# Sorting by source spread over the first sums by its turns, x1 updates in pairs, four message groups in the dense pass

### Which function is being tuned?

```python
x = _layernorm(x + (1 + eps) * x + segment_sum(relu(x[src] + edge_attr_48), dst))
# layer 1: sums of x[src] * rsqrt(out_deg)[src] by dst, then a 48 x 48 product and relu
x = _layernorm(x + relu(where(in_deg > 0, agg, x) @ W1.T + b1))
# layer 2: sums of norm * x[dst] by src, then a product and relu
x = _layernorm(x + relu(agg @ W2.T + b2))
# layer 3: gates from an MLP over edge_attr_40 (silu), cosine cutoff, sums by src
x = _layernorm(x + _layernorm(x + agg / tot) * gamma + beta)
```

### What does the change do?

The pieces of the sort are cut at its turns: two after the group of index 1, one after each other group, from index 0 on. The updates of x1 take two blocks at a time (the last one alone), the second in the buffer DU[1], and signal both at the end; ScalarE's staging between them is laid out anew. Four message groups, instead of three, stand in the second dense pass, one of them a pair earlier, and the ones in the MLP are spread again.

```diff
--- before.py
+++ after.py
@@ -30,10 +30,9 @@
 AHEAD = 4
 REC_PAIRS, SRC_PAIRS, LAST_PAIRS = 6, (2, 3, 4, 5), 4
 SORT_P = EP // SORT_C
-GROUPS, QUOTA = -(-CE // 8), 9
-SORTING = {c: 1 if c == 3 else 2 for c in range(3, 14)}
-EARLY = {11: 0, 12: 1, 13: 2}
-MESSAGES = {24 * (c - 2) // 11: c for c in range(3, 14)}
+GROUPS = -(-CE // 8)
+EARLY = {10: 0, 11: 1, 12: 2, 13: 3}
+MESSAGES = {24 * (c - 3) // 10: c for c in range(4, 14)}
 SKIP = float(1 << 20)
 HALF_NODES = NP // 2
 UP, DOWN = 256 - HALF_NODES, 65536 + 256 + HALF_NODES - 1
@@ -675,9 +674,9 @@
                 act.wait_ge(own.sem, own.now())
                 act.sem_inc(S["rows_ready"], 1)
 
-            STAGED = {0: (0, 1), 3: (2, 3), 6: (4, 5)}
-            for i in range(NBLK):
-                norm([(0, su[:, :, :])])
+            STAGED = {0: (0, 1), 2: (2,), 4: (3,), 6: (4, 5)}
+            for i in range(0, NBLK, 2):
+                norm([(0, su[:, :, :])] + pair[1:] if i + 1 < NBLK else [(0, su[:, :, :])])
                 for c in STAGED.get(i, ()):
                     to_stage1(c)
 
@@ -1288,9 +1287,9 @@
 
             ordering = sort(own, ask, answered, pos2)
 
-            def sort_on():
-                for _ in range(QUOTA):
-                    if next(ordering, "end") in ("turn", "end"):
+            def sort_to_turn():
+                for step in ordering:
+                    if step == "turn":
                         break
 
             dve.wait_ge(S["ea48"], 16)
@@ -1308,8 +1307,8 @@
                 one(scan(0))
                 dve.sem_inc(S["xs_free"], 1)
                 one(V.tensor_copy(M[:, cols, :], sums[:, 0, :, 1:H + 1].rearrange("p d c -> p c d")))
-                for _ in range(SORTING.get(i, 0)):
-                    sort_on()
+                for _ in range(2 if i == 1 else 1):
+                    sort_to_turn()
             for _ in ordering:
                 pass
             dve.sem_inc(S["srt_ready"], 1)
@@ -1334,10 +1333,10 @@
                 if with_counts:
                     one(V.scalar_tensor_tensor(cnt[:, :], pre[:, :], carry[:, D:D + 1], cnt[:, :], ALU.mult, ALU.add))
 
-            def carried(cols, mask=pre, n=R):
-
-                one(V.tensor_tensor(su[:, :, :], along(mask[:, cols]), down(shift), ALU.mult))
-                one(V.tensor_tensor(M[:, cols, :], M[:, cols, :], su[:, :, :], ALU.add))
+            def carried(cols, mask=pre, n=R, work=su):
+
+                one(V.tensor_tensor(work[:, :, :], along(mask[:, cols]), down(shift), ALU.mult))
+                one(V.tensor_tensor(M[:, cols, :], M[:, cols, :], work[:, :, :], ALU.add))
 
             mean, inverse, shift = mu, srs, carry[:, 0:D]
 
@@ -1399,14 +1398,18 @@
                         st[h].n += 32
                     dve.sem_inc(S["out_ready"], 2)
 
-            for i in range(NBLK):
-                cols = bass.ds(i * R, R)
-                carried(cols)
-                for c in (2 * i, 2 * i + 1):
-                    dve.wait_ge(rows_in[c].sem, rows_in[c].up(H))
-                one(V.scalar_tensor_tensor(su[:, :, :], XS[:, cols, :], c2e[:, 0:1], M[:, cols, :], ALU.mult, ALU.add))
-                norm([(0, su[:, :, :], su[:, :, :], XS[:, cols, :])])
-                dve.sem_inc(S["rows_new"], 1)
+            for i in range(0, NBLK, 2):
+                units = []
+                for h in range(min(2, NBLK - i)):
+                    cols, work = bass.ds((i + h) * R, R), (su, DU[1])[h]
+                    carried(cols, work=work)
+                    for c in (2 * (i + h), 2 * (i + h) + 1):
+                        dve.wait_ge(rows_in[c].sem, rows_in[c].up(H))
+                    one(V.scalar_tensor_tensor(work[:, :, :], XS[:, cols, :], c2e[:, 0:1], M[:, cols, :],
+                                               ALU.mult, ALU.add))
+                    units.append((h, work[:, :, :], work[:, :, :], XS[:, cols, :]))
+                norm(units)
+                dve.sem_inc(S["rows_new"], len(units))
 
             def taken(h, x):
```

### What does the profiler show before the change?

The page is one execution under the profiler, slowest core; times in us unless marked ns, Lnnn a source line. Parts: engine busy times, 40 slices in busy tenths (PEclk is TensorE's granted clock), DMA queues, the critical chain, the costliest instruction groups (busy, mean ns, idle before and its releaser), DMA issues.

```text
span 3051.2 us, 12809 instructions
## 1 busy us (share of the span) xinstructions
PE 591.0 (19%) x2848; PEld 485.2 (16%) x2848; DVE 1927.5 (63%) x2735; ACT 631.3 (21%) x1121; POOL 1856.7 (61%) x1768
## 2 busy tenths in 40 slices
PE   2530000000016676555323100000430000000000
PEld 0210000000015675444323100000330000000000
DVE  2586321389856777645534735998349999948872
ACT  1640000012113333211111101222112223221110
POOL 4237777730375772566277767777556676574776
PEclk8775555555556655666655555555555555555555
DMA  3038511278403443322490093443122223110000
GB/s 118 7 109 315 172 21 21 78 278 312 157 26 111 144 145 116 77 57 57 37 61 16 12 76 101 135 144 121 50 60 72 86 69 103 58 41 9 17 16 15
DMA packets 158468, 276.21 MB, mean 91 GB/s; under 512 B 88601, under 2 KB 113507, under 8 KB 158259
## 3 DMA queue, kind: packets, MB, share of 16 engines
q1 hardware_dynamic: 96675, 206.39, 23.7%
q0 software_dynamic: 56448, 44.23, 8.5%
q10 hardware_dynamic: 5264, 24.74, 2.3%
HBM read 142.41 MB, written 138.17 MB: 92 GB/s over the span
## 4 chain that ended last, share of the span: by engine, by line
DVE 36%; POOL 19%; issue 15%; another core or an unknown queue 11%; ACT 7%; PE 6%; DMA 4%; SPq 1%; ACTq 0%; DVEq 0%; POOLq 0%
POOL out L511 7%; POOL x_table L511 5%; POOL XD L474 4%; DVE du L1350 4%; DVE var L1356 3%; POOL ring L459 2%; POOL x_with_degree L511 2%; DVE do L1367 2%; PE psT L887 2%; DVE mu L1347 2%; DVE sumb L1275 2%; DVE psS L1347 2%; DVE sq L1480 2%; ACT GX L652 2%
## 5 line engine op out<-in xcount | busy, mean ns | idle before, releaser
L511 POOL DMA_INDIRECT x_with_degree<-sumb,put x196 | 218.5, 1115 | 248.7 <-ACTq L676 190.0
L596 ACT ACTIVATE sq<-du 128x1344 f32<-128x1344 f32 x126 | 165.2, 1321 | 761.0 <-issue 387.0
L474 POOL DMA_INDIRECT XD<-in_xaux,srcI x196 | 203.8, 1040 | 180.4 <-DVEq L1257 94.0
L459 POOL DMA_INDIRECT ring<-x_with_degree,srcI x196 | 208.7, 1065 | 152.7 <-DVEq L1427 93.0
L511 POOL DMA_INDIRECT x_table<-sumb,put x196 | 211.5, 1079 | 145.0 <-ACT sumb L623 72.5
L459 POOL DMA_INDIRECT ring<-h_by_src,zs x196 | 213.4, 1089 | 105.6 <-issue 64.7
L459 POOL DMA_INDIRECT ring<-x_table,srcI x196 | 198.5, 1013 | 119.3 <-issue 63.6
L511 POOL DMA_INDIRECT out<-sumb,put x196 | 202.5, 1033 | 94.8 <-issue 60.8
L459 POOL DMA_INDIRECT ring<-edge_records,dstI x196 | 201.9, 1030 | 79.3 <-issue 57.6
L474 POOL DMA_INDIRECT XD<-xa_table,dstI x196 | 197.9, 1009 | 60.0 <-issue 60.0
L870 PE MATMUL psG<-ident,tail 128*49 128x128 f32 x10 | 4.5, 447 | 949.1 <-DVEq L1049 872.0
(11 more groups left out here) (318 smaller groups left out, 2891.5 us busy)
## 6 DMA issues: line engine op xcount, KB each, us to landing
din<-in_xaux SPq DMA_DIRECT2D x56, 728.0 KB
xa_table<-din SPq DMA_DIRECT2D x28, 728.0 KB
x_table<-GX SPq DMA_DIRECT2D x28, 686.0 KB
x_with_degree<-GX SPq DMA_DIRECT2D x28, 686.0 KB
din<-x_table SPq DMA_DIRECT2D x28, 686.0 KB
x_table<-do SPq DMA_DIRECT2D x28, 672.0 KB
din<-x_table SPq DMA_DIRECT2D x28, 672.0 KB
out<-do SPq DMA_DIRECT2D x28, 672.0 KB
```

What stands on the lines that cost most here:

```text
L459: pool.indirect_dma_start(ring[:, h, t, 0:w], None, table, bass.IndirectOffsetOnAxis(ap=of[:, c * H + t:c * H + t + 1], axis=0), **skip).t ...
L474: pool.indirect_dma_start(XD[:, t, 0:w], None, table, bass.IndirectOffsetOnAxis(ap=of[:, t:t + 1], axis=0)).then_inc(rows[c].sem, rows[c]. ...
L511: pool.indirect_dma_start(table, bass.IndirectOffsetOnAxis(ap=put[:, c * H + t:c * H + t + 1], axis=0), rows_of[:, h, t, :], None, bounds_ ...
L596: nc.scalar.activation(sq[:, h, :, :], u, ACT.Square).then_inc(S["squared"], 1)
```

### How long did it take before?

| what | value |
|---|---|
| median of three runs | 3037.47 us |
| profiled execution, its own time | 3053.06 us |
| its span | 3051.2 us |
| granted TensorE clock, mean | 0.548 |
| VectorE busy | 1927.5 us (63%) |
| GpSimd busy | 1856.7 us (61%) |
| ScalarE busy | 631.3 us (21%) |
| TensorE busy | 591.0 us (19%) |

### Faster or slower?

Change in run time: +2.5%.

The kernel after took 3124.14 us, the median of ten runs, beside 3049.26 us for ten runs of the kernel before: a ratio of 1.0248, interval 1.0207 to 1.0288, slower by 2.5%. The ratio leaves out one slow run of each kernel, 3567.04 us after and 3088.45 us before. The profiled execution of after took 3142.3 us.

The account below looks back on a forecast made before the run. Time was taken to follow VectorE's program order: first sums, sort, dense pass, updates, second dense pass. From 3037, 89 gained through sort and dense pass, 12 lost by the late scatter, zero for the fourth message group: 2960 us, range 2925 to 2998.

Parts of the forecast that it names:

- Where the slow stretch comes from: VectorE's sort: its slow tail, eight compares in 25.2 us with idle time before operations, is caused by GpSimd's back-to-back gathers.
- When it begins: Sort beside the gathers: these close up near 340 us, with four parts (29 compares) of the sort left by then.
- seven groups' time earlier: Sort cut at turns: it starts this much earlier, ends near 460 us instead of 566; dense pass near 480, gaining 105.
- What the late part would cost: Sort's end: four parts cost about 18, 25, 21 and 22 us, the three sums between them about 10 each.
- The dense pass beside the gather: First dense pass: ten pairs at 16.5 us beside the gather and four at 14.3 end near 702 us: 89 gained.
- Updates in pairs, and staging: Updates: about 10 us saved on VectorE, but first scatter about 12 later, holding back staging and second dense pass: net minus 12.
- The fourth message group: Second dense pass and MLP: it only moves about 5 us of VectorE from the MLP into the dense pass: zero.
- The way to the other side: Dense pass stalled beside the gather, GpSimd's gather stretched, scatter no earlier, 12 us lost: 3049 us; slower given 0.02.

### Why was the prediction wrong?

I forecast 2960 us, between 2925 and 2998, and a kernel faster by over 1% with a chance of 0.92. It took 3124.14 us, slower by 2.5%.

**The main cause.** The change put the sort's first 60 steps in one burst behind the first group of sums, while GpSimd was gathering. A compare of the sort is two short VectorE operations and a wait for their end. From 229 us on such waits ended late, and they stayed so until the sort was done: in 230 to 268 us VectorE ran 28 instructions instead of 93, and the dense pass behind the sort started at 666 us instead of 585. The new placement of the sort alone, with nothing else of the change, made the kernel slower by 2.0% (1.0133 to 1.0271); with the old placement and all the rest of the change it was level with before (1.0007, 0.9966 to 1.0048). Begun just as early, but in pieces of at most nine steps, two behind every group of sums, the sort made the kernel faster than before, 2967.21 us or 0.9703 (0.9601 to 0.9805): the unbroken burst was the fault, not the early start.

**Where the slow stretch comes from: right in part.** I took GpSimd's gathers to be what slows VectorE. They are needed for it, but they are not enough. With the second gather held until the sort was done, a compare went from 2.8 to 0.53 us and the kernel took 2991.29 us, 0.9763 of before. But with a third small operation put into each compare, GpSimd paused once for 25.66 us for want of freed groups, and after that VectorE ran 126 instructions in 40 us beside 29 gathers, without a late wait.

**When it begins: the step that failed.** The prediction said that the gathers "close up near 340 us", and that whatever is sorted ahead of that is fast. In the kernel before, the gathers ran at nearly their full rate from 200 us on: 28 in the 38 us from 230, where VectorE was fast, and 16 in the 20 us from 345, where it was slow. The first late compare came at 325 us, with a gather every 1.25 us before it and after it. GpSimd's own counts in those two windows show that their density was not what changed. What sets in is a mode, and its date moves with how VectorE's work is laid out. I moved 60 steps as if their speed belonged to their place in time; but as one burst behind the first group they brought the mode on at 229 us, and in pieces of nine behind every group it came at 358. The sort was to end near 460 us and ended at 656. The prediction also let it start "seven groups' time earlier"; its first step moved by three groups, from 223.4 to 207.8 us.

**What the late part would cost: wrong through that step.** The prices held; the count did not. Four of the parts between the sort's turns (its transposes by TensorE), and three groups of sums, were to lie in the slow stretch. In fact all 14 turns and 13 of the 14 groups did. A group of sums takes 5.2 us fast (207.0 to 212.2 before) and 10.1 us slow. Before the change only the last three groups were slow.

**The dense pass beside the gather: not put to the test by the change.** The gather was over at 652 us, before the pass began, so the pass took 193 us instead of 206 and gave 13 us back. The experiments did test the price of 16 to 16.5 us a pair, which the prediction put down to the gather. In the kernel with short pieces from the first group, whose pass started at 467 us in the slow mode, the pairs came 15.6, then 16.8 us apart while the gather ran. With the gather held until the sort was done, so that it ran beside the whole pass but outside the slow mode, they came 13.7 to 14.3 us apart. The size held, but it is the price of the mode.

**Updates in pairs, and staging: the delay holds, its price is not shown.** The first scatter came 24.3 us behind the first update instead of 15.1, 9 us later, where 12 were forecast. With the old placement of the sort these parts and the messages together changed nothing that could be measured: 1.0007, between 10 us less and 15 us more, so that neither the 12 us of loss nor zero is ruled out in the whole time. In its own stretch, from the first update to the first product taken in the second dense pass, it cost 7 us: 110.2 us in the change and 110.1 with only the sort placed as before, against 103.6 before and 103.5 with the sort's new placement alone.

**The fourth message group: near zero in sum, wrong in size.** It was to move 5 us from the MLP into the second dense pass. The MLP shrank by 18 us in the change, and by 21 with the sort placed as before. The second dense pass grew by 22 us in the change, but took 331 us instead of 334 with the sort placed as before, so its growth does not come from the fourth group alone, and its cause stays open.

**The way to the other side.** It put a loss at 3049 us down to a dense pass stalled beside the gather. The measured 3124 us lie 75 us beyond even that, and the loss came from the sums and the sort, not from that pass. The chance of 0.02 for slower rested on the step above: nothing but one date, 340 us, stood for the state of the slow mode, and no rival in which it set in earlier was priced.

### What carries over to other kernels?

Where the same instructions take 0.5 us in one stretch and 2.8 in another, set the other engines' columns of both stretches side by side before you name the cause and move work by it: what is equal in both did not make the difference by itself. Chains of many small dependent VectorE operations can become dear beside a stream of GpSimd's indirect DMAs, and stay so until the stream pauses; cut them up, mix them with long operations, or hold the stream until they are done. Here short pieces between the sums made the kernel faster than before by 3.0%, and holding the stream made it faster by 2.4%.

### What did the runs show of the hardware?

While GpSimd issued indirect DMAs back to back (one in 1.25 us, or 29 in 40 us beside the dense pass), VectorE was in one of two modes. In the slow one, waits between dependent instructions ended on a raster of about 0.7 us (idle times of 0.9, 1.6, 2.3, 3.0 and 3.7 us), so that compares of 128x128 came mostly 2.1 or 2.8 us apart instead of 0.53, and pairs of blocks in the dense pass 16.8 us apart instead of 13.7 to 14.3 beside the same gathers. A third operation in each compare, of 0.06 us and without a semaphore update, made it 4.2 us; one of the two updates left out changed nothing. The operations themselves kept their 0.29 us. Other engines' waits are held up too. In the timeline of before, VectorE, one instruction at a time answered by TensorE:

```profile
97.74 0.53 DVE L1244 TENSOR_SCALAR GX<-GX 128x784 bf16<-128x784 int16 x1 [5.18 <-remote]
102.64 0.42 DVE L1244 TENSOR_SCALAR GX<-GX 128x784 bf16<-128x784 int16 x1 [4.37 <-remote]
106.15 1.78 DVE L1244 TENSOR_SCALAR GX<-GX 128x784 bf16<-128x784 int16 x5 [3.09 <-remote]
```

The last gather of the first batch ended at 98.1 us; the waits are still 4.37 and 3.09 us, and then, 8 us after it, five operations follow one another. That looks as if something that had piled up was worked off first.

What the thing is that queues isn't settled. A queue of one entry for each instruction would be one reading. The Trainium skill, "NOTIFIC — the notification-queue block", section "7.1 Overflow: three behaviours, one of which stalls the engine", says that the block which writes the trace records does one of three things when the ring of a queue is full, and that in one setting it stalls the producer. No run here shows whether that is at work, since every run here was traced.

Nor is the onset settled. The first late waits came at 222.9 us with a third operation in each compare, 229.3 in the change, 358.5 with short pieces from the first group and 325.1 in the kernel before. In the 10 us from 210 VectorE ran 45, 35, 24 and 14 instructions in these four. The first three come in that order and the last does not, and no run varied that rate by itself. Nor did the sum with GpSimd's instructions over longer stretches sort the runs: with short pieces 124 beside 36 in 50 us were carried without a stall, and after the pause in the run with a third operation 126 beside 29 in 40 us.

One more thing goes with the burst. Beside the long operations of the sums the gathers are drawn out, from 0.94 us to as much as 1.9 us before the change. In the burst they were not: in the 18 us from 210 GpSimd issued 15 of them, against 14 with short pieces and 12 before the change. Whether that takes part in the onset is not shown. That the mode ends when GpSimd pauses was seen twice, after 375 and after 483 us, and both times it stayed away when the gathers came back. After the first batch it did come back: that batch of gathers ended at 98 us, and beside the second, from 192 us on, the slow mode set in again.
